# A preln graph layer on eight cores: the eight matmuls of zeros ahead of the products with W are left out

**Profiler page.** How to read it: one execution, slowest core, us unless ns; L and a number is a source line. 1 busy time by engine, 2 the same in 40 slices (tenths; PEclk the granted TensorE clock), 3 DMA queues, 4 the chain that set the end, 5 groups by cost and what they waited for, 6 DMA issues and landing times.

```text
span 695.0 us, 6454 instructions; the slowest of 8 cores (666.4 to 695.0 us)
## 1 busy us (share of the span) xinstructions
PE 524.4 (75%) x1280; PEld 259.6 (37%) x1280; DVE 359.1 (52%) x548; ACT 241.5 (35%) x370; POOL 392.3 (56%) x386
## 2 busy tenths in 40 slices
PE   0758549555535587975787765999699999999997
PEld 0423223222212233322333222344235546566786
DVE  4745554433543274543533753755377555554643
ACT  2434343222223253333332333332233334444540
POOL 2633633779998944456667686539877663100014
PEclk9978888886767898999868897899989999999999
DMA  7999999999999999999999999999999999999993
GB/s 298 427 421 427 422 426 422 423 419 423 419 421 418 422 372 410 425 422 419 425 422 425 421 414 415 366 405 420 422 405 406 419 418 405 379 429 420 424 413 147
DMA packets 41223, 282.10 MB, mean 406 GB/s; under 512 B 4576, under 2 KB 4704, under 8 KB 18912
## 3 DMA queue, kind: packets, MB, share of 16 engines
q1 hardware_dynamic: 38304, 276.45, 96.1%
q10 hardware_dynamic: 2880, 5.24, 2.0%
HBM read 279.58 MB, written 2.10 MB: 405 GB/s over the span
## 4 chain that ended last, share of the span: by engine, by line
DMA 57%; PE 17%; DVE 12%; POOL 8%; issue 4%; ACT 1%; SPq 1%; DVEq 0%; POOLq 0%; ACTq 0%
DMA row_sb<-rows 49%; PE acc L548 11%; DMA at<-turned 7%; POOL at_sum L807 7%; DVE sums L686 7%; PE acc L590 3%; DVE parts L753 3%; PE acc L578 2%; ACT row_sb L622 1%; DVE at L796 1%; ACT hd_own L652 0%; POOL dis_own L834 0%; DVE blocks L743 0%; DVE folded L747 0%; PE acc L572 0%
## 5 line engine op out<-in xcount | busy, mean ns | idle before, releaser
L548 PE MATMUL acc<-at,xs 128*128 128x512 f32 (+1 forms) x752 | 362.4, 642 | 147.8 <-ACT xs L628 147.8
L807 POOL TENSOR_TENSOR at_sum<-at_sum,at 128x512 f32<-128x512 f32 (+1 forms) x282 | 324.6, 1151 | 135.0 <-DMA at<-turned 103.4
L686 DVE TENSOR_REDUCE sums<-row_sb 128x1 f32<-128x1368 f32 (+1 forms) x135 | 212.4, 1574 | 273.0 <-DMA row_sb<-rows 272.9
L548 PEld LDWEIGHTS acc<-at,xs 128*128 128x128 f32 x752 | 159.6, 216 | 346.1 <-issue 343.4
L622 ACT ACTIVATE row_sb<-row_sb 128x1368 f32<-128x1368 f32 (+1 forms) x135 | 180.7, 1338 | 281.6 <-DMA row_sb<-rows 281.2
L548 PE MATMUL acc<-at,hd_own 128*128 128x512 f32 (+1 forms) x280 | 106.4, 532 | 1.8 <-ACT hd_own L652 1.8
L817 POOL TENSOR_TENSOR dis<-dis,mhalf 128x1 f32<-128x1 f32 x48 | 26.5, 551 | 104.7 <-DVE dis L691 104.7
L548 PEld LDWEIGHTS acc<-at,hd_own 128*128 128x128 f32 x280 | 53.0, 190 | 54.3 <-issue 52.4
L628 ACT ACTIVATE xs<-xs,dis 128x256 f32<-128x256 f32 x44 | 22.4, 508 | 109.8 <-POOL dis L817 109.8
L711 DVE TENSOR_SCALAR xs<-xs,mv,rstd 128x256 f32<-128x256 f32 x48 | 33.4, 702 | 1.0 <-POOL rstd L823 1.0
L823 POOL TENSOR_TENSOR rstd<-vare,mhalf 128x2 f32<-128x2 f32 x24 | 17.0, 709 | 22.8 <-DVE vare L706 21.8
(11 more groups left out here) (45 smaller groups left out, 144.7 us busy)
## 6 DMA issues: line engine op xcount, KB each, us to landing
row_sb<-rows SPq DMA_DIRECT2D x90, 1368.0 KB, 11.8
row_sb<-rows SPq DMA_DIRECT2D x45, 1360.0 KB, 12.3
at<-turned SPq DMA_DIRECT2D x64, 512.0 KB, 14.0
at<-turned SPq DMA_DIRECT2D x31, 1024.0 KB, 12.8
at<-rows SPq DMA_DIRECT2D x6, 1368.0 KB, 14.8
xs<-x_others ACTq DMA_DIRECT2D x20, 256.0 KB, 8.0
at<-rows SPq DMA_DIRECT2D x2, 1360.0 KB, 14.7
hd_own<-x_own SPq DMA_DIRECT2D x4, 512.0 KB, 12.7
```

The source lines that it names most:

```text
L548: last = pe.matmul(acc[h][a][:, at_column:at_column + T * CHUNKS[c][5]], scaled[:, h * T:(h + 1) * T], chunk_tile(c, j), start=(k == FIRST ...
L686: nc.vector.tensor_reduce(row_sum(q), row_piece(q), AX_X, ALU.add).then_inc(dve_summed, 1)
L807: nc.gpsimd.tensor_tensor(columns, columns, chunk_tile(c, j), ALU.add).then_inc(chunk_added, 1)
```

**Starting point.**

- time, median of 3 runs: 696.38 us
- span of the profiled execution (core 3, the slowest of 8): 695.0 us
- spans of the four worker cores: 693.6, 695.0, 694.8, 693.6 us
- spans of the four other cores: 666.4 to 666.6 us
- PE busy: 524.4 us (75%)
- DVE, ACT, POOL busy: 359.1, 241.5, 392.3 us
- DMA traffic: 282.10 MB, mean 406 GB/s
- granted clock, 645.6 to 695.0 us of the span: 1.00

**Task.**

```python
# x: 8192 x 256 f32, adj: 8192 x 8192 f32, W: 256 x 256, b: 256
def _L0_gnn_ref(x, adj, W, b):
    deg = adj.sum(axis=1)
    dis = (deg + 1e-8) ** (-0.5)
    a_norm = dis[:, None] * adj * dis[None, :]
    h = a_norm @ x
    return h @ W.T + b
h = jnp.maximum(_layernorm(x, axis=-1), 0.0)
return x + _L0_gnn_ref(h, adj, W, b)
```

**Modification.** The tile `zeros`, its fill on GpSimd, TensorE's wait for it and the eight matmuls of zeros are left out. In each bank the first product with W (`j` = 0, `h` = 0) now has `start=True`; the other three, those of the second column half among them, have `start=False`. The number of fills that VectorE waits for goes from 2 to 1.

```diff
-        zeros = ctx.enter_context(nc.sbuf_tensor("zeros", [1, T], mybir.dt.bfloat16))
...
-        FILLS = 2
+        FILLS = 1
...
                 for g in range(2):
-                    pe.matmul(acc[g][a][:, :], zeros[0:1, :],
-                              zeros[0:1, :].rearrange("p (r c) -> p r c", r=1).to_broadcast([1, BANK // T, T]),
-                              start=True, stop=False)
                     for j in range(2):
                         m = 2 * g + j
                         for h in range(HALVES):
                             pe.matmul(acc[g][a][:, j * FD:(j + 1) * FD], agg(h, a)[:, m * T:(m + 1) * T], wT[:, h, :],
-                                      start=False, stop=False)
+                                      start=(j == 0 and h == 0), stop=False)
...
-            pe.wait_ge(fills_ready, FILLS)
             pe.wait_ge(ident_ready, IDENT_STEPS)
...
-            nc.gpsimd.memset(zeros[:, :], 0.0).then_inc(fills_ready, 1)
```

**After the run.** The kernel needs nearly the same time, 0.44% less.

| | before | after |
|---|---|---|
| time, median of 5 runs each | 696.53 us | 693.55 us |
| lowest to highest | 695.66 to 698.67 us | 692.71 to 694.83 us |
| ratio, 95% interval | | 0.9956 (0.9939 to 0.9974) |
| span of the profiled execution, slowest core | 695.0 us (core 3) | 693.1 us (core 1) |
| worker cores in it | 693.6, 695.0, 694.8, 693.6 us | 693.1, 690.4, 689.8, 689.2 us |

The account below looks back on a forecast made before the run. The prediction took TensorE to bound the kernel where the change acts. Eight banks at 0.50 us each give 4.0 us, so 696.4 - 4.0 = 692.4 us, with a range of 691.5 to 693.6 us.

Parts of the forecast that it names:

- TensorE sets the end where the change acts: From about 600 us on, the chain of waits runs on TensorE's matmuls without a break, at granted clock 1.00.
- the fill and the wait at the start lie off the path: GpSimd's fill of zeros and TensorE's wait at the start were put off the path, with no gain counted for them.
- A matmul of zeros costs a bank 0.50 us, 4.0 us in all: Products with W: a bank takes 2.24 us, eight matmuls without zeros between 1.74 us; eight banks give 4.0 us.
- The price beyond the matmul's own step comes from the pipeline emptying on either side: Small weight load and matmul of zeros cost a bank 0.5 us, above their 0.32 us step, as the pipeline empties around them.
- All of it reaches the end: At the end, slack of 2.8 us at ScalarE's hW tile and 0.4 us at GpSimd's bias additions leaves little or nothing lost.
- some tenths: Possible loss at the end, some tenths of a us, if VectorE and GpSimd slow each other where they now overlap.
- The way to the other side: Earlier loads and products settle into different waits, giving back 4 us and more, about 697.5 us; slower by over 0.2%: 0.03.

**Why the prediction was right.**

**TensorE sets the end where the change acts: right.** The kernel is faster because TensorE no longer runs the eight matmuls of zeros in its stage of the products with W, which lies on the chain to the end. Eight matmuls fewer made it about as much faster as eight more made it slower: with sixteen instead of eight it took 703.22 us against 698.19 us (ratio 1.0063, interval 1.0043 to 1.0082), with none 693.55 against 696.53 us (0.9956, 0.9939 to 0.9974), and, with only the matmuls taken out and their fill and wait kept, 693.88 against 698.19 us (0.9937, 0.9919 to 0.9956). The last of these also bears out that the fill and the wait at the start lie off the path.

**A matmul of zeros costs a bank 0.50 us, 4.0 us in all: right, 0.51 us and 4.1 us.** The chain on the profile's page has 0.32 us for such a matmul, and the prediction took its price instead from the pace of the same product shape elsewhere in the trace. The stage of the products with W went from 17.9 to 13.81 us. This is the main cause of the gain. The forecast of 692.4 us took 4.0 us off 696.4 us; 693.55 us was measured, 1.2 us above it and 0.05 us inside the upper end of the range of 691.5 to 693.6 us. Single runs lie between 692.71 and 694.83 us, so that the median fell inside is in part luck. The gain of 3.0 us is known to 1.8 to 4.2 us, and 4.1 us is just inside that.

**The price beyond the matmul's own step comes from the pipeline emptying on either side: right, and it goes with the single row of the operands.** With one row of zeros among products of 128 rows, TensorE's weight loads stood idle 0.33 us before the small load and 0.23 us before the next product's. With 128 rows of zeros in the same bf16 matmul both gaps were gone, a bank (eight products and one matmul of zeros) took 1.94 us instead of 2.24 us, and the kernel 695.03 against 697.43 us. With one row in f32 both gaps stayed. So neither the type nor the opening of the bank makes them: a second matmul of zeros in an open bank cost the same 0.52 us. Only 1 and 128 rows were measured, with both operands changed together, and what in the chip ties the row count to the overlap of weight loads is not shown.

The Trainium skill, "TensorE: Matmul & The Clock Gate", section "LDWEIGHTS (loading the stationary operand)", states that a weight load takes its time by columns and not by the rows it contracts over. The trace agrees on the load alone, but for 8 ns: 90 ns with one row and 98 ns with 128. What differs is whether it runs beside the matmul ahead of it. The same page, section "The mechanism", states in its list of what overlaps that a weight load does so with matmuls in flight only where their row groups differ; a few lines above, it also lets a load go ahead where it targets the background weight buffer. The measurement decides against the first as it stands: loads of 128 rows ran under matmuls of 128 rows without a gap (64 matmuls in 13.81 us), and the loads at a change from 128 rows to one, and back, did not.

**All of it reaches the end: the step that was slightly off.** The prediction let the whole 4 us through, because slack was left on two other engines: 2.8 us at the last hW tile that ScalarE scales and 0.4 us at the last of GpSimd's bias additions. Both were worked out from one core of one execution, and both depend on the last power, the GpSimd step that gives the last degree factor. On the core that was read, this step began 30.7 us after the stage of the products with W had begun. In the changed kernel, on the core with the same 30.7 us, the bias additions ended 0.4 us before VectorE's last quarter, as predicted (676.30 + 9.30 = 685.60 us against 680.81 + 5.18 = 685.99 us). On the slowest core the distance was 31.5 us: the additions ended 9.8 us after the last power had begun, the last quarter of VectorE waited 0.61 us for them, and this wait is in the profiled span of 693.1 us. With only the matmuls taken out, three of four worker cores had 31.4 to 31.9 us there, and the latest lost 1.1 us so. The prediction had allowed for some tenths, by two engines that slow each other; the additions hardly slowed (9.30 us for four instead of 9.27 us), they came late.

Whether this accounts for the 1.2 us above the forecast is not settled, and the runs speak against giving it much. With the bias additions cut to one column the changed kernel took 693.98 us, and on the same chip the kernel with only the matmuls taken out and its additions whole took 693.88 us. Nor do the runs show that a microsecond is missing: on that chip taking only the matmuls out lowered the median by 4.3 us and the mean span of the worker cores by 4.4 us (695.4 to 691.0 us). Worker cores of one execution lie 2.6 us apart on average, before as after, because the stream of loads and products reaches the last stage at different times. A difference of 1 us between two medians of five is within that.

**The way to the other side**, a new pattern of waits upstream that gives the 4 us back, did not come. In the changed kernel the worker cores' mean span was 690.8 us. Side by side on one chip, with the bias additions cut to one column in both, the change took it from 694.7 us (11 runs) to 690.9 us (5 runs).

**What to carry to other kernels.**

Price a small instruction on a saturated engine by what its neighbours do without it, not by its own time or its step in the chain: here 0.32 us in the chain was 0.51 us in the pace. Where a matmul with few rows stands among full ones, look at the idle time of the weight loads on both sides; leaving it out is best, and padding it to the same rows already gave back 0.30 of 0.51 us. And check the slack behind a gain on every core and in more than one execution: here the distance that decides it lay between 29.6 and 30.7 us on the worker cores of the one profile read, and between 30.7 and 32.1 us in a profile of the same kernel with the bias additions cut. Where the slack (0.4 us) is smaller than such a spread, a part of the gain turns into a wait on the latest core.

**What the runs showed of the hardware that was not expected.**

- A matmul of zeros with 128 rows was cheaper than one with a single row: 0.22 us against 0.51 us in the pace of the banks, with the same 512 bf16 columns. Rows between 1 and 128 were not measured.
- Opening a bank with `start=True` on a product instead of on a matmul of its own costs no time: 13.81 us for 64 matmuls in eight banks, the pace of the 128 late ones (27.79 us). The Trainium skill, "PSUM — Partial Sum Buffer", section "The four PSUM rules", has the form that the change uses among its idioms: the clearing flag only on the first matmul issued into a bank, so that later groups on other columns find their marks clear and overwrite.
- A chain that ended last can change from 17% TensorE to 6% though TensorE is only 0.6 us from setting the end: the chain follows the last releaser, however narrow its lead.
